# Row maximum fused with the score product, slope on ScalarE, adjacency square transposed

**Profiler page.** How to read it: one execution, slowest core, us unless ns; L and a number is a source line. 1 busy time by engine, 2 the same in 40 slices (tenths; PEclk the granted TensorE clock), 3 DMA queues, 4 the chain that set the end, 5 groups by cost and what they waited for, 6 DMA issues and landing times.

```text
span 115.5 us, 2508 instructions; the slowest of 8 cores (114.1 to 115.5 us)
## 1 busy us (share of the span) xinstructions
PE 108.8 (94%) x794; PEld 101.8 (88%) x794; DVE 88.2 (76%) x252; ACT 73.3 (63%) x191; POOL 54.4 (47%) x110
## 2 busy tenths in 40 slices
PE   7799999999999999999999999999898898989990
PEld 7699898999999999999999999989786697978990
DVE  0367688668789889799999899998887998884201
ACT  4155556678786888878687977877734547455430
POOL 6335964262207423608409824408797287272300
PEclk9999999999999999999999999999999999999999
DMA  2798000000000000000000000000000001001011
GB/s 72 126 313 302 17 0 6 0 0 0 3 9 0 3 0 0 6 0 0 0 0 0 6 3 0 0 6 0 0 0 3 0 9 45 0 0 45 0 51 45
DMA packets 2361, 3.09 MB, mean 27 GB/s; under 512 B 523, under 2 KB 1836, under 8 KB 2348
## 3 DMA queue, kind: packets, MB, share of 16 engines
q1 hardware_dynamic: 2348, 2.92, 8.6%
HBM read 2.40 MB, written 0.52 MB: 25 GB/s over the span
## 4 chain that ended last, share of the span: by engine, by line
PE 72%; issue 8%; POOL 8%; DVE 4%; DMA 3%; ACT 2%; SPq 0%; POOLq 0%; ACTq 0%
PE psum L740 14%; PE psum L753 9%; PE psum L747 7%; PE psum L758 7%; PE psum L763 7%; PE psum L759 7%; PE psum L925 6%; PE psum L733 6%; DMA adj_nat<-adj 3%; PE psum L773 3%; POOL rstd L347 2%; POOL y L362 2%; PE psum L969 2%; POOL score_rs L379 1%; POOL state_lo L369 1%
## 5 line engine op out<-in xcount | busy, mean ns | idle before, releaser
L369 POOL TENSOR_TENSOR state_lo<-state,state_hi 128x256 fp32r<-128x256 f32 x20 | 16.6, 831 | 28.3 <-ACT state_hi L649 28.3
L758 PE MATMUL psum<-m_hi,gate_hi 128*128 128x256 f32 x60 | 18.4, 307 | 0.0
L763 PE MATMUL psum<-m_lo,gate_hi 128*128 128x256 f32 x60 | 16.7, 283 | 0.2 <-DVE m_lo L396 0.2
L759 PE MATMUL psum<-m_hi,gate_lo 128*128 128x256 f32 x60 | 16.8, 280 | 0.0
L662 ACT ACTIVATE r_gate<-psum,gate_b 128x256 f32<-128x256 f32 x20 | 9.3, 475 | 5.0 <-PE psum L763 4.7
L347 POOL TENSOR_TENSOR rstd<-var_eps,minus_half 128x2 f32<-128x2 f32 x16 | 11.8, 738 | 1.1
L925 PE MATMUL psum<-rh,gate_u 128*128 128x256 f32 x40 | 11.9, 382 | 0.0
L740 PE MATMUL psum<-both_tr_hi,ht_hi 128*128 128x256 f32 x40 | 11.8, 318 | 0.0
L340 POOL TENSOR_SCALAR var_eps<-moments_of 128x2 f32<-128x2 f32 x16 | 3.5, 216 | 17.5 <-DVE moments_of L426 17.1
L763 PEld LDWEIGHTS psum<-m_lo,gate_hi 128*128 128x128 f32 x60 | 11.1, 188 | 0.5 <-DVE m_lo L396 0.4
L758 PEld LDWEIGHTS psum<-m_hi,gate_hi 128*128 128x128 f32 x60 | 11.3, 189 | 0.2
(11 more groups left out here) (147 smaller groups left out, 321.4 us busy)
## 6 DMA issues: line engine op xcount, KB each, us to landing
x<-x SPq DMA_DIRECT2D x4, 128.0 KB, 5.4
gate_raw<-gates SPq DMA_DIRECT2D x1, 512.0 KB, 6.7
out<-x SPq DMA_DIRECT2D x4, 128.0 KB, 1.7
weight_raw<-weight SPq DMA_DIRECT2D x1, 448.0 KB, 6.3
theta_raw<-theta SPq DMA_DIRECT2D x1, 320.0 KB, 6.3
adj_nat<-adj SPq DMA_DIRECT2D x2, 128.0 KB, 4.0
adj_tr<-adj_t SPq DMA_DIRECT2D x1, 256.0 KB, 5.7
bias_rows<-bias SPq DMA_DIRECT2D x1, 33.0 KB
```

Source lines behind the costliest of these rows:

```text
L369: pool.tensor_tensor(state_lo[g], state[g], state_hi[g].bitcast(F32), ALU.subtract).then_inc(state_lo_set, 1)
L758: pe.matmul(out, gate_hi[:, which, :], v_hi, start=start, stop=False, skip_group_check=True)
L759: return pe.matmul(out, gate_lo[:, which, :], v_hi, start=False, stop=False, skip_group_check=True)
L763: return pe.matmul(out, gate_hi[:, which, :], v_lo, start=False, stop=False, skip_group_check=True)
```

**Starting point.**

- time, median of 3 runs (range): 118.31 us (117.86 to 118.8)
- profiled execution, its time: 117.31 us
- its span on the slowest core: 115.5 us
- TensorE matmul busy: 108.8 us (94%)
- VectorE busy: 88.2 us (76%)
- ScalarE busy: 73.3 us (63%)
- GpSimd busy: 54.4 us (47%)

**Computes.**

```python
# x (32, 256, 128), adj (256, 256), layers with a residual around each
h = relu(layernorm(x)); x = x + chebyshev_relu(h, adj, adj, Theta1, bias)   # hops over adj and adj^2
h = relu(layernorm(x)); x = x + gated_graph(h, adj, adj, ..., steps=5)      # r, z gates, tanh candidate
h = relu(layernorm(x)); x = x + attention(h, a)
h = relu(layernorm(x)); x = x + conv(h, adj, adj, weight)                   # hops over adj, adj^2, adj^3

def attention(x, a):                       # gamma = beta = adj
    e = (x @ a_i)[:, :, None] + (x @ a_j)[:, None, :]
    e = (e - mean) * rsqrt(var + 1e-14) * adj + adj
    e = where(e >= 0, e, 0.2 * e)
    return sigmoid(einsum('bij,bjd->bid', softmax(e, axis=1), x))
```

**Modification.**

- The scores are made in two steps: ScalarE copies the row tile out of PSUM with the shift added, and one VectorE operation multiplies it by the adjacency and keeps the row maximum. The slope (0.2 for negatives) of the tile moves to ScalarE; VectorE applies the slope to the two maxima of a graph at once.
- The variances of layers 2 and 3 are made on VectorE instead of GpSimd.
- GpSimd's norms subtract the mean itself; the negated means fall away.
- The square of the adjacency is copied to SBUF in full precision, and its transpose comes from four transposes instead of three products.
- The lists of turns of all engines, and the banks, are new.

```diff
@@ GpSimd
-                def minus_mean_of(layer): ...
                 def norm_of(layer, out, source):
                     def step(g, k):
-                        pool.wait_ge(minus_mean_set[layer], at(f"minus_mean{layer}", g))
                         pool.wait_ge(rstd_set[layer], at(f"rstd{layer}", g))
                         for t in range(NT):
-                            last = pool.tensor_scalar(tiles(out[g], t), tiles(source[g], t), minus_mean[layer][g][:, t:t + 1],
-                                                      rstd[layer][g][:, t:t + 1], ALU.add, ALU.mult)
+                            last = pool.tensor_scalar(tiles(out[g], t), tiles(source[g], t), moments_of[layer][g][:, 3 * t + 1:3 * t + 2],
+                                                      rstd[layer][g][:, t:t + 1], ALU.subtract, ALU.mult)
@@ VectorE
+                def power0_low(g, k):
+                    dve.wait_ge(power_hi_set[0], 1)
+                    dve.wait_ge(adj2_set, 1)
+                    low_of(adj2_lo, adj2[:], adj2_hi, power_lo_set[0])
+                def var_eps_of(layer, scale):
...
+                        dve.wait_ge(stats_set[layer], at(f"stats{layer}", g))
+                        dve.tensor_scalar(var_eps[layer][g], spread_sum, scale / D, scale * LN_EPS, ALU.mult, ALU.add).then_inc(var_eps_set[layer], 1)
                 def scores_of(t):
                     def step(g, k):
-                        dve.wait_ge(shift_set, at("shift", g))
-                        dve.wait_ge(row_sum, at("row", g))
+                        mine = tiles(scores[g], t, N)
+                        dve.wait_ge(raised_set[t], at(f"raised_t{t}", g))
                         dve.wait_ge(adj_t_landed, 16)
-                        dve.scalar_tensor_tensor(tiles(scores[g], t, N), bank("row", g)[:, 0:N], shift[g][:, t:t + 1], adj_tr[:, t, :],
-                                                 ALU.add, ALU.mult).then_inc(scores_set[t], 1)
+                        dve.tensor_tensor_reduce(mine, mine, adj_tr[:, t, :], 1.0, LOWEST, ALU.mult, ALU.max,
+                                                 accum_out=top[g][:, t:t + 1]).then_inc(scores_set[t], 1)
-                def leaky_of(t): ...
-                        dve.scalar_tensor_tensor(mine, mine, LEAK, mine, ALU.mult, ALU.max).then_inc(leaky_set[t], 1)
-                def top_of(t): ...
-                        dve.tensor_reduce(top[g][:, t:t + 1], tiles(scores[g], t, N), AX.X, ALU.max).then_inc(top_set[t], 1)
-                def nbias_of(t): ...
-                        dve.tensor_scalar(nbias[g][:, t:t + 1], top[g][:, t:t + 1], score_rs[g], -1.0, ALU.mult, ALU.mult).then_inc(nbias_set[t], 1)
+                def peak_step(g, k):
+                    for t in range(NT):
+                        dve.wait_ge(scores_set[t], at(f"scores_t{t}", g))
+                    dve.scalar_tensor_tensor(peak[g], top[g], LEAK, top[g], ALU.mult, ALU.max).then_inc(peak_set, 1)
+                def nbias_step(g, k):
+                    dve.wait_ge(peak_set, at("peak", g))
+                    dve.wait_ge(score_rs_set, at("rs", g))
+                    dve.tensor_scalar(nbias[g], peak[g], score_rs[g], -1.0, ALU.mult, ALU.mult).then_inc(nbias_set, 1)
@@ ScalarE
+                def square_copy(g, k):
+                    act.wait_ge(power_sum[0], 1)
+                    act.activation(adj2.rearrange("p t n -> p (t n)"), bank("power0"), ACT.Copy).then_inc(adj2_set, 1)
+                def raised_of(t):
+                    def step(g, k):
+                        act.wait_ge(row_sum, at("row", g))
+                        act.wait_ge(shift_set, at("shift", g))
+                        act.activation(tiles(scores[g], t, N), bank("row", g)[:, 0:N], ACT.Identity, bias=shift[g][:, t:t + 1]).then_inc(raised_set[t], 1)
+                def leaky_of(t):
+                    def step(g, k):
+                        mine = tiles(scores[g], t, N)
+                        act.wait_ge(scores_set[t], at(f"scores_t{t}", g))
+                        act.activation(mine, mine, ACT.Prelu, alpha=LEAK).then_inc(leaky_set[t], 1)
                 def weights_of(t): ...
-                        act.wait_ge(nbias_set[t], at(f"nbias_t{t}", g))
+                        act.wait_ge(nbias_set, at("nbias", g))
+                        act.wait_ge(leaky_set[t], at(f"leaky_t{t}", g))
@@ TensorE
                 def power1(g, k):
                     out = take("power1", 0, 0, power_lo_set[1], 1)
-                    pe.wait_ge(adj_lo_set, NT)
-                    pe.wait_ge(adj_t_lo_set, 1)
-                    node_product(out, adj_nat_hi, adj_tr_hi, True)
-                    node_product(out, adj_nat_hi, adj_tr_lo, False)
-                    node_product(out, adj_nat_lo, adj_tr_hi, False).then_inc(power_sum[1], 1)
+                    pe.wait_ge(ident_set, 1)
+                    pe.wait_ge(adj2_set, 1)
+                    for t in range(NT):
+                        for r in range(NT):
+                            last = pe.transpose(out[:, r * N + t * P:r * N + (t + 1) * P], adj2[:, t, r * P:(r + 1) * P], ident[:])
+                    last.then_inc(power_sum[1], 1)
@@ the start of TensorE's turns
-    wake@0 turn_adj@2 turn0:0@6 hop0_a@7 hop0_a_low power0@0 power0_rest power1@5 turn0:1@6 out0:0@1 hop0_b@3
+    wake@0 turn_adj@3 turn0:0@6 power0@5 power0_rest hop0_a@1 hop0_a_low turn0:1@4 out0:0@0 power1@2 out0:1@5
@@ ScalarE's turns around the scores of graph 0
-    z_gate:1.4 state_hi:3.3 ht_hi:3.3 cand:1.4 r_gate:2.4 m_hi:3.3 z_gate:2.4 weights_t1:0 cand:2.4 r_gate:3.3
+    raised_t0:0 raised_t1:0 m_hi:2.4 state_hi:3.3 ht_hi:3.3 z_gate:1.4 cand:1.4 r_gate:2.4 leaky_t0:0 m_hi:3.3
+    leaky_t1:0 z_gate:2.4 weights_t0:0 cand:2.4 weights_t1:0 r_gate:3.3 power2_hi z_gate:3.3 cand:3.3 h2:1 tanh:0
```

More of the change, by code:

```diff
@@ L38 @@
 LEAK = 0.2
+LOWEST = -3.4028234663852886e38
 WAKES = 8
@@ L56 @@
[L56 to L65, removed]
+    stats0:0 norm0:0 adj_lo stats0:1 adj_t_lo h0_lo:0 norm0:1 bias_lo stats0:2 stats0:3 power0_lo norm0:2 h0_lo:1
@@ new lines @@
+    norm0:3 power1_lo h0_lo:2 x1:0 stats1:0 gate_lo norm1:0 x1:1 stats1:1 ht_lo:0.0 h0_lo:3 norm1:1 m_lo:0.0 x1:2
+    stats1:2 ht_lo:1.0 rh:0.0 norm1:2 kept:0.0 lift:0.0 state:0.0 ht_lo:2.0 m_lo:1.0 ht_lo:0.1 rh:1.0 m_lo:2.0
+    m_lo:0.1 kept:1.0 lift:1.0 rh:0.1 state:1.0 rh:2.0 kept:0.1 lift:0.1 state:0.1 ht_lo:1.1 kept:2.0 lift:2.0 x1:3
+    ht_lo:0.2 state:2.0 m_lo:1.1 stats1:3 m_lo:0.2 ht_lo:2.1 norm1:3 rh:0.2 rh:1.1 ht_lo:3.0 m_lo:2.1 kept:0.2
+    kept:1.1 lift:0.2 state:0.2 rh:2.1 m_lo:3.0 lift:1.1 ht_lo:0.3 state:1.1 kept:2.1 lift:2.1 state:2.1 m_lo:0.3
@@ new lines @@
+    ht_lo:1.2 rh:3.0 kept:3.0 rh:0.3 ht_lo:2.2 m_lo:1.2 kept:0.3 lift:0.3 state:0.3 rh:1.2 lift:3.0 m_lo:2.2
+    state:3.0 ht_lo:0.4 kept:1.2 lift:1.2 state:1.2 rh:2.2 m_lo:0.4 ht_lo:3.1 kept:2.2 rh:0.4 lift:2.2 ht_lo:1.3
+    m_lo:3.1 state:2.2 kept:0.4 lift:0.4 state:0.4 rh:3.1 ht_lo:2.3 m_lo:1.3 x2:0 kept:3.1 stats2:0 lift:3.1
+    var_eps2:0 m_lo:2.3 state:3.1 rh:1.3 rh:2.3 kept:1.3 ht_lo:3.2 lift:1.3 state:1.3 kept:2.3 lift:2.3 m_lo:3.2
+    state:2.3 spread:0 ht_lo:1.4 square:0 rh:3.2 variance:0 ht_lo:2.4 m_lo:1.4 kept:3.2 shift:0 lift:3.2 state:3.2
@@ new lines @@
+    rh:1.4 scores_t0:0 m_lo:2.4 scores_t1:0 ht_lo:3.3 kept:1.4 lift:1.4 peak:0 state:1.4 rh:2.4 nbias:0 m_lo:3.3
+    x2:1 kept:2.4 stats2:1 inv_t0:0 var_eps2:1 lift:2.4 state:2.4 inv_t1:0 rh:3.3 values_t1:0 x2:2 values_t0:0
+    stats2:2 kept:3.3 var_eps2:2 lift:3.3 state:3.3 power2_lo spread:1 square:1 x3:0 ht_lo:3.4 variance:1 stats3:0
+    var_eps3:0 shift:1 m_lo:3.4 scores_t0:1 scores_t1:1 rh:3.4 spread:2 peak:1 square:2 nbias:1 h3_lo:0 kept:3.4
+    variance:2 lift:3.4 state:3.4 inv_t0:1 shift:2 values_t0:1 x2:3 inv_t1:1 stats2:3 var_eps2:3 values_t1:1
@@ L66 @@
+    scores_t0:2 scores_t1:2 peak:2 nbias:2 x3:1 stats3:1 var_eps3:1 inv_t0:2 values_t0:2 inv_t1:2 values_t1:2
+    spread:3 square:3 variance:3 h3_lo:1 x3:2 shift:3 stats3:2 var_eps3:2 scores_t0:3 scores_t1:3 peak:3 nbias:3
+    result:0 inv_t0:3 values_t0:3 inv_t1:3 values_t1:3 h3_lo:2 result:1 x3:3 stats3:3 var_eps3:3 h3_lo:3 result:2
     result:3
@@ L84 @@
-    h3_hi:1 tanh:2 h3_turned:1 hops3:1 hop_c:1 weights_t0:3 weights_t1:3 h3_hi:2 tanh:3 h3_turned:2 hops3:2 hop_c:2
-    h3_hi:3 h3_turned:3 hops3:3 hop_c:3
+    adj_hi adj_t_hi h0_hi:0 bias_hi h0_turned:0 power0_hi power0_copy h0_turned:1 h0_hi:1 hops0_a hops0_b power1_hi
+    h0_hi:2 h0_hi:3 h0_turned:2 hops0:1 gate_hi hops0:2 h1_hi:0 state0:0 state_hi:0.0 m_hi:0.0 h1_hi:1 hops0:3
+    r_gate:0.0 state0:1 h0_turned:3 state_hi:1.0 z_gate:0.0 cand:0.0 h1_hi:2 m_hi:1.0 state0:2 state_hi:0.1
+    state_hi:2.0 ht_hi:0.1 r_gate:1.0 m_hi:2.0 m_hi:0.1 z_gate:1.0 cand:1.0 r_gate:0.1 warm r_gate:2.0 z_gate:0.1
@@ new lines @@
+    cand:0.1 ht_hi:1.1 z_gate:2.0 state_hi:1.1 cand:2.0 ht_hi:0.2 state_hi:0.2 m_hi:1.1 m_hi:0.2 ht_hi:2.1
+    state_hi:2.1 r_gate:0.2 r_gate:1.1 h1_hi:3 m_hi:2.1 z_gate:0.2 state0:3 z_gate:1.1 cand:0.2 state_hi:3.0
```

(92 more changed lines are left out.)

73 lines of the change are left out of this document (10 added, 63 removed).

**Estimate beforehand.** The prediction took TensorE to bound the kernel, so savings elsewhere pay only where they close its gaps. From 118.3 us it took 1.0 us of TensorE work and 0.8 us of gaps: 116.5 us, range 114.9 to 118.4.

**Outcome.** The edit cost 0.65% of the run time.

| | before | change |
|---|---|---|
| median of 20 runs each | 118.31 us | 119.61 us |
| ratio of undisturbed runs, 95% interval | 1 | 1.0065 (1.0035 to 1.0096) |
| spans of the 8 cores, profiled execution | 114.1 to 115.5 us | 115.1 to 118.5 us |
| cores with mean granted clock under 0.99 | 16 of 128 | 30 of 72 |

The profiled execution of the change took 120.25 us; its rows are read on core 2, which kept its clock, and the lost clock is shown on core 3.

The account below looks back on a forecast made before the run.

Parts of the forecast that it names:

- GpSimd loses eight negated means and eight variances: In the attention, GpSimd was to shed eight negated means of 238 ns each and eight variances; no separate gain in time.
- Freer VectorE queues close 0.8 us of TensorE's gaps: In the attention, less VectorE work was to close about 0.8 of the 2.0 us TensorE idles between 76 and 103 us.
- 1.0 us of TensorE work, sure to go: Second adjacency power: four transposes, some 0.4 us, replace twelve matmuls, 1.4 us, so 1.0 us was to go.
- The square is now made ahead of the first hop: Adjacency square at the start: its new place was to give the low half slack for the ScalarE copy, about 0.6 us.
- The fused product and maximum: Attention scores on VectorE: the maximum fused with the product was to cost about what the product did, 0.48 us.
- the fall to about 20: Attention: VectorE loses 6.8 us, gains about 2.5 us, and was to drop from 24 busy us of 27 to about 20.
- ScalarE serving gates and scores in order: Attention: waiting score steps hold the next graph's gate; attention grows 2.5 us, kernel 119.8 us; slower by over 1%: 0.11.

**Why the prediction was wrong.**

**The outcome.** 116.5 us was forecast, with 114.9 to 118.4 as range. The change measured 1.0065 (1.0035 to 1.0096) of the kernel before, median 119.61 us against 118.31. The main cause is one word: GpSimd's norm subtracts the mean instead of adding a negated one, and takes 802 ns (median) instead of 471 ns for a tile. With adding norms put back and all else as changed, the kernel took 117.3 us, 0.9918 (0.988 to 0.9956) of the kernel before: that word costs 1.5%, all that the change would win and more. The second cause is the new start, in which TensorE idles and loses clock. With both put right, the idle start filled with products of zeros, the kernel took 116.38 us:

| ratio to before | start as changed | TensorE's idle start filled |
|---|---|---|
| norms subtract | 1.0065 | 0.9995 |
| norms add | 0.9918 | 0.9862 |

That 116.38 us is near the forecast is chance. Cut the run at VectorE's third `x1` step (third graph through its first layer), first `x2` step (first graph through the gated layer) and last `result` step: the late part gave 2.3 us where 0.8 was forecast, and the two parts ahead of it, which were to give 1.0 us, took 0.9 us more together. In the change itself they took 1.85 us more than before in the profiled executions, the late part 0.3 us less.

**"GpSimd loses eight negated means and eight variances": this step failed.** I counted the steps that went and took the one that was rewritten to cost what it had. GpSimd's norms went from 8.5 to 13.7 us of busy time. They lie on the path: TensorE transposes their result, and it waited for them four times, 1.6 us in all, where it had waited once, 0.3 us. From the first x2 step to the last result the change took 51.2 us; with adding norms it took 49.2 us. With the start filled and only the word changed besides (the mean added instead of subtracted, which leaves the norm wrong) it took 48.6 us, in one run.

**"Freer VectorE queues close 0.8 us of TensorE's gaps": right in mechanism, given back.** From the first x2 step on, TensorE's listed waits for VectorE fell from 1.7 to 0.8 us on core 2, but those for GpSimd's norms rose by 1.3 us, and its idle time between 76 and 103 us went up from 2.04 to 2.33 us. With adding norms and a filled start it is 1.22 us, 0.82 us less than before. In time the late part gained 0.3 us as changed, and 2.3 us (51.45 to 49.2) once the norms added. The term was too small as well as given back.

**"1.0 us of TensorE work, sure to go": wrong.** The transposed square alone, put into the kernel before, made it take 1.0062 (1.002 to 1.0105) times as long (119.16 us), with an estimated 0.94 us less work (twelve steps of 0.115 us against four of 0.11). On a core that kept its clock in both and whose graph 1 began at the same time (6.12 and 6.13 us), the third x1 came at 22.06 us against 21.59. The start waits for inputs and for the norm made from them, and the twelve products had filled that wait: TensorE stood 1.1 us for graph 1's norm there, 0.2 us for a norm before. More cores also lost clock (19 of 64 with a mean under 0.99, 16 of 128 before). TensorE busy in the rows did not mean that TensorE set the end there. Nor does the copy of the square delay only the low half, as I wrote: the transposes wait for it too, 0.2 us in this kernel.

**"The square is now made ahead of the first hop", read as slack: it was part of the other loss.** After four products the square needs the low half of the transposed adjacency; VectorE makes that behind the moments of graph 1, which wait for a DMA. On three of eight cores TensorE stood 0.8 to 2.2 us for it, and the granted clock fell to 0.50 on six of eight, four of which had only shorter waits at the start, of 0.7 to 1.8 us for the adjacency's DMA. The same reordering alone in the kernel before cost 1.7 us (120.04 us, 1.0148). But with the first hop put back ahead of the square the changed kernel took 1.0048 (1.002 to 1.0077), and with the low half made first 1.0046 (1.0007 to 1.0084), neither clear of its 1.0065: how the loss divides between the order and the missing products is not shown. Filling the idle time of the changed kernel with products of zeros brought it from 1.0065 to 0.9995, with no core of 80 under a mean clock of 0.99 where the change had 30 of 72; so the lost clock, not the waits themselves, carries this part. As the slowest of eight cores is the time, one core in trouble suffices. The Trainium skill says in TensorE: Matmul & The Clock Gate, section "Loop structure matters more than you think", that a long DMA wait between matmuls lets the clock drop to half. By that rule the products behind such a wait run at half clock, and the trace agrees: 0.50 after 2.0 us idle on the slowest core, and on three others after 1.7 to 1.8 us of waiting for the adjacency's DMA.

**What held.** The fused product and maximum cost 432 ns plus 80 ns of read-out, near the 0.48 us assumed. VectorE's load from 76 to 103 us fell from 23.7 to 21.4 us, less than the fall to about 20 that I counted on: I put the saving of all four graphs into that stretch, though graph 0's scores begin ahead of it, and left out the read-outs of 80 ns. From 62 to 112 us, where all of them lie, it fell by 3.1 us where I had counted 4.3. The rival that I named, ScalarE serving gates and scores in order, did not bring the loss: with ScalarE doing the score work and the norms adding, the late part is 2.3 us shorter than before. With the scores made by VectorE as before, the changed kernel (with the old start's order) took 121.44 us, slower still, though its lists of turns were not made for that.

**What stays open.** Of the 1.23 us that the middle part (third x1 to first x2) grew, 0.68 us is work moved behind the milestone and 0.4 us a wait of TensorE for `rh` (the reset gate times the state, which VectorE makes); removing that wait was not tried. With adding norms and a filled start, the run up to the first x2 step is still 0.9 us longer than before, and the trace gives a place to no more than these 0.4 us of it. Nor was it tried to land graph 1's input earlier, which the start now waits for.

**What to carry to other kernels.**

When a change rewrites an operation to save a small one beside it, price the rewritten one first: here eight steps of 238 ns (mean) were saved and sixteen made 319 ns longer. Work taken off TensorE where it waits for inputs saves nothing and may cost the clock: ask what fills the wait afterwards, on the core whose input lands last. And a stretch of 9s under PE tells that TensorE had work, not that it was the bound.

**What the hardware showed that I had not expected.**

- GpSimd's two-step norm on 128x128 f32 took 448 ns (median) with add and multiply and 798 ns with subtract and multiply, same operands, same place. Which of the chip's workings makes the difference, no run shows.
- On VectorE the norm with subtract and multiply did not have that price: 416 ns mean for a tile of the same size in the kernel before.
- Fifteen microseconds of a run can hang on one landing: in the changed kernel with the low half or the first hop moved ahead, the third x1 came 14.8 to 15.1 us after the moments of graph 1 began on every core at full clock, whether these began at 6.1 or at 8.7 us.
- Seven more products of zeros (three at the start, four before the rest of the square) took 0.7% off the time of the changed kernel.
- Recorded idle time of TensorE understates what a faster neighbour gives: with adding norms its idle time from the first x2 to the last result fell from 2.66 to 1.22 us (mean of eight cores), 1.4 us, and the part by 2.0 us.
